# Normalising product in two instructions, longer first warming, and new instruction orders in an eight-core vision transformer kernel

**Profiler page.** The page is one execution under the profiler, slowest core; times in us unless marked ns, Lnnn a source line. Parts: engine busy times, 40 slices in busy tenths (PEclk is TensorE's granted clock), DMA queues, the critical chain, the costliest instruction groups (busy, mean ns, idle before and its releaser), DMA issues.

```text
span 510.6 us, 11291 instructions; the slowest of 8 cores (505.1 to 510.6 us)
## 1 busy us (share of the span) xinstructions
PE 495.9 (97%) x3491; PEld 440.5 (86%) x3491; DVE 339.2 (66%) x1195; ACT 394.0 (77%) x1320; POOL 245.0 (48%) x255
## 2 busy tenths in 40 slices
...
## 3 DMA queue, kind: packets, MB, share of 16 engines
...
## 4 chain that ended last, share of the span: by engine, by line
PE 87%; DMA 6%; DVE 3%; ACT 1%; issue 1%; SPq 1%; DVEq 0%; ACTq 0%
PE bank_q L1006 18%; PE bank_t L1152 11%; PE bank_q L1081 9%; PE bank_s L1130 8%; PE bank_c L1174 7%; PE bank_s L1141 7%; PE bank_c L1186 7%; PE bank_q L985 5%; PE bank_q L1017 5%; PE bank_q L1100 5%; PE bank_q L1094 4%; DMA values<-v_flow 2%; DMA values<-in_w_q 2%; DMA xrun<-in_x 2%; PE bank_q L992 1%
## 5 line engine op out<-in xcount | busy, mean ns | idle before, releaser
L1775 POOL TENSOR_TENSOR prob<-prob,by_row 99x394 f32<-99x394 f32 x160 | 146.4, 920 | 184.2 <-DVE by_row L1652 112.0
L1299 ACT ACTIVATE prob<-bank_s,by_row 99x197 f32<-99x197 f32 x192 | 79.4, 430 | 13.3 <-DVE by_row L1638 8.1
L1309 ACT ACTIVATE probt<-bank_t 99x396 f32<-99x396 f32 x160 | 75.8, 504 | 12.9 <-PE bank_t L1152 11.7
L1152 PEld LDWEIGHTS bank_t<-ident,prob 99*99 99x99 f32 x640 | 70.6, 166 | 9.4 <-issue 6.3
L1152 PE MATMUL bank_t<-ident,prob 99*99 99x99 f32 x640 | 77.0, 254 | 0.8 <-ACT probt L1309 0.6
L1769 POOL TENSOR_TENSOR ss<-ss,eps_pow 128x12 f32<-128x12 f32 (+2 forms) x26 | 59.0, 2271 | 22.7 <-DVE ss L1550 22.7
L1638 DVE TENSOR_REDUCE by_row<-bank_s 99x2 f32<-99x394 f32 x96 | 50.6, 563 | 19.9 <-PE bank_s L1141 19.5
L1630 DVE CUSTOM_DVE_ANT_0 prob<-bank_s,dist 99x197 f32<-99x197 f32 x128 | 41.0, 360 | 33.6 <-PE bank_s L1130 23.0
L1299 ACT ACTIVATE prob<-prob,by_row 99x197 f32<-99x197 f32 x128 | 57.3, 455 | 2.8 <-DVE by_row L1630 2.3
L1287 ACT ACTIVATE turned_qk<-bank_q,aff 128x197 f32<-128x197 f32 x96 | 44.2, 520 | 10.8 <-PE bank_q L1094 9.0
L1174 PE MATMUL bank_c<-probt,values 99*96 99x197 f32 (+1 forms) x256 | 50.2, 331 | 0.0
...
## 6 DMA issues: line engine op xcount, KB each, us to landing
...
```

The source lines that it names most:

```text
L1152: ins = nc.tensor.transpose(bank_t[n % BANKS_T][0:ROWS, kt_ * COLS + r * ROWS:kt_ * COLS + (r + 1) * ROWS], prob[n % 4][:, r, TILE_AT[kt_] ...
L1299: ins = nc.scalar.activation(prob[n % 4][:, r, 0:SEQ], a, ACT.Exp, bias=negmax[n % 4][:, r:r + 1], scale=-1.0 if head.att else 1.0, accum_ ...
L1309: nc.scalar.activation(probt[n % PROBTS][:, :, :].rearrange("p a n -> p (a n)"), bank_t[n % BANKS_T][0:ROWS, 0:2 * COLS], ACT.Copy).then_i ...
L1775: nc.gpsimd.tensor_tensor(pr, pr, rec[n % 4][:, :].unsqueeze(2).to_broadcast([ROWS, TILES, SEQ]), ALU.mult).then_inc(s_prob, 1)
```

**Old kernel.**

| | before |
|---|---|
| median of 3 runs, us | 513.01 (512.21 to 513.11) |
| profiled execution, us | 512.36 |
| its span on the slowest core, us | 510.6 (all cores 505.1 to 510.6) |
| TensorE busy, us | 495.9 (97%) |
| VectorE busy, us | 339.2 (66%) |
| ScalarE busy, us | 394.0 (77%) |
| GpSimd busy, us | 245.0 (48%) |
| granted TensorE clock of the cores | 0.993 to 1.000 |

**Computes.**

```python
tokens = einsum('npd,hd->nph', patches, W) + b            # 196 patches of 768 pixels, 192 wide
h = concat([class_token, tokens]) + pos_embed             # 197 rows per image

z = layernorm(h)
logits = q(z) @ k(z).T * 96 ** -0.5 + pos_bias            # 8 heads of 96
h = h + (softmax(logits) @ v(z)) @ w_o

z = layernorm(h)
q, k, v = split(z @ qkv_w + qkv_b)                        # 12 heads of 64
q = layernorm(q, q_norm_w, q_norm_b); k = layernorm(k, k_norm_w, k_norm_b)
o = softmax(q * 64 ** -0.5 @ k.T) @ v
h = h + (gates(z) * o) @ proj_w + proj_b                  # 2 shared heads, top 2 of 10 routed
```

**Patch.** normalise_qk multiplies the 24 heads of queries and keys in two instructions of 12 heads, each with its own wait for its norms, and raises its semaphore twice for each run; the turn waits for twice the value. The first warming has 20 products instead of 10. The five lists have new orders; they hold the same pieces as before (the head of four of them is shown; ACT_WORK and the rest of the others differ in the same way). In the list of loads the patches of run 1 now come before those of run 0, and the first weights (first_wv) before the patches of run 2.

```diff
 PE_WORK = """
...
-score:a0.2 qk1:0.8 tok:4.0 qk1:0.9 score:a0.3 score:a0.4 turn_p:a0.0 qk1:0.10 turn_p:a0.1 qk1:0.11 turn_p:a0.2
-mix:a0.0 score:a0.5 tok:5.0 mix:a0.1 score:a0.6 score:a0.7 turn_p:a0.3 turn_p:a0.4 score:a1.0 turn_p:a0.5
-mix:a0.2 mix:a0.3 tok:6.0 score:a1.1 mix:a0.4 turn_p:a0.6 turn_p:a0.7 mix:a0.5 score:a1.2 score:a1.3 v1:1.0
...
+score:a0.2 score:a0.3 qk1:0.8 qk1:0.9 turn_p:a0.0 score:a0.4 tok:4.0 qk1:0.10 turn_p:a0.1 tok:5.0 score:a0.5
+turn_p:a0.2 qk1:0.11 mix:a0.0 mix:a0.1 turn_p:a0.3 turn_p:a0.4 score:a0.6 score:a0.7 mix:a0.2 score:a1.0
+turn_p:a0.5 v1:1.0 tok:6.0 score:a1.1 mix:a0.3 mix:a0.4 score:a1.2 turn_p:a0.6 turn_p:a0.7 mix:a0.5 score:a1.3
...
 DVE_WORK = """
-positions:0.0 new_h:0.0 normalise1:0.0 new_h:1.0 sum_distances:0.0 sum_distances:0.1 split_lo1:0.0
-normalise1:1.0 extend_distances:0.0 w1_low:0.0 new_h:2.0 new_h:3.0 normalise1:2.0 split_lo1:1.0 normalise1:3.0
-split_lo1:2.0 w1_low:0.1 split_lo1:3.0 v_copy:0.0 w1_low:0.2 v_copy:0.1 head_means:0.0 maxes:a0.0 maxes:a0.1
...
+positions:0.0 new_h:0.0 normalise1:0.0 sum_distances:0.0 split_lo1:0.0 new_h:1.0 sum_distances:0.1 w1_low:0.0
+extend_distances:0.0 new_h:2.0 normalise1:1.0 normalise1:2.0 new_h:3.0 split_lo1:1.0 split_lo1:2.0
+normalise1:3.0 w1_low:0.1 split_lo1:3.0 v_copy:0.0 w1_low:0.2 v_copy:0.1 head_means:0.0 maxes:a0.0 maxes:a0.1
...
 SP_WORK = """
-first_tok:0.0 load_x:0.0 first_pos:0.0 load_x:1.0 first_rel:0.0 store_positions:0.0 load_x:2.0 first_wv:0.0
-load_x:3.0 move_h:0.0 load_positions:2.0 move_h:1.0 load_positions:3.0 first_wq:0.0 first_wk:0.0 move_h:2.0
-load_x:5.0 write_distances:0.0 load_positions:4.0 load_w2:0.0 read_distances:0.0 load_wp:0.0 load_w2:0.1
-load_x:4.0 move_h:4.0 load_x:6.0 load_positions:6.0 load_positions:5.0 move_h:3.0 move_bias:0.0 load_h:1.0
-move_h:5.0 load_biases:0.0 load_wo:0.0 load_x:7.0 load_h:0.0 move_h:6.0 load_positions:8.0 load_h:2.0
...
+first_tok:0.0 load_x:1.0 first_pos:0.0 load_x:0.0 first_rel:0.0 store_positions:0.0 first_wv:0.0 load_x:2.0
+load_positions:3.0 move_h:0.0 load_positions:2.0 load_x:3.0 move_h:1.0 first_wq:0.0 first_wk:0.0
+write_distances:0.0 load_positions:5.0 load_w2:0.0 read_distances:0.0 load_biases:0.0 load_x:5.0 load_w2:0.1
+move_h:2.0 load_positions:4.0 load_x:4.0 load_wo:0.0 load_wp:0.0 load_x:6.0 move_h:3.0 load_h:1.0 move_h:4.0
+load_h:0.0 load_x:7.0 move_bias:0.0 load_positions:6.0 move_h:6.0 move_h:5.0 move_v:0.0 load_positions:7.0
...
-WARM_UP = (10, 6, 16, 10)
+WARM_UP = (20, 6, 16, 10)
 KEEP_WARM = 4

@@ -1083,7 +1083,7 @@
                 elif name[0] == "ft":
                     j = name[1]
                     if j == 0:
-                        pe.wait_ge(s_qn, LAST_RUN[img] + 1)
+                        pe.wait_ge(s_qn, 2 * (LAST_RUN[img] + 1))
                     for k in (1, 0):
                         for t, row, n, at in turning(img):
                             a, rows = k * V_W + j * 128, row + n
@@ -1552,10 +1552,12 @@
             def normalise_qk(t):
 
                 n = LENGTH[t]
-                dve.wait_ge(s_qrstd, ev(t, 2, 1))
-                view = qk2[0:n, IN_RING[t], :].rearrange("p (h d) -> p h d", d=FD)
-                nc.vector.tensor_tensor(view, view, ss[0:n, t % 2, :].unsqueeze(2).to_broadcast([n, 2 * FH, FD]),
-                                        ALU.mult).then_inc(s_qn, 1)
+                for half in range(2):
+                    dve.wait_ge(s_qrstd, ev(t, 2, half))
+                    heads = slice(half * FH, (half + 1) * FH)
+                    view = qk2[0:n, IN_RING[t], :].rearrange("p (h d) -> p h d", d=FD)[:, heads, :]
+                    nc.vector.tensor_tensor(view, view, ss[0:n, t % 2, heads].unsqueeze(2).to_broadcast([n, FH, FD]),
+                                            ALU.mult).then_inc(s_qn, 1)
 
             def gate_logits(img):
```

More of the change, by code:

```diff
@@ L167 @@
[L167 to L176, removed]
@@ new lines @@
+turn_p:a1.2 turn_p:a1.3 x2t:0.0 score:a1.7 mix:a1.0 mix:a1.1 x1t:5.0 turn_p:a1.4 mix:a1.2 turn_p:a1.5 mix:a1.3
+qk2:0.0 qk2:0.1 turn_p:a1.6 qk2:0.2 x1t:6.0 mix:a1.4 mix:a1.5 turn_p:a1.7 v2:0.0 mix:a1.6 mix:a1.7 v2:0.1 v1:2.0
+qk1:2.0 out:1.0 qk1:2.1 out:2.0 qk1:2.2 qk1:2.3 score:a2.0 v1:2.1 x2t:1.0 score:a2.1 qk1:2.4 qk2:1.0 qk2:1.1
+qk2:1.2 qk1:2.5 turn_p:a2.0 qk1:2.6 qk1:2.7 score:a2.2 v2:1.0 v2:1.1 qk1:2.8 qk1:2.9 score:a2.3 x2t:2.0
+score:a2.4 v1:2.2 turn_p:a2.1 qk1:2.10 qk1:2.11 score:a2.5 v1:2.3 qk2:2.0 ft:0.0 mix:a2.0 mix:a2.1 qk2:2.1
@@ new lines @@
+turn_p:a2.2 score:a2.6 score:a2.7 turn_p:a2.3 qk2:2.2 ft:0.1 turn_p:a2.4 mix:a2.2 mix:a2.3 ft:0.2 score:f0.0
+turn_p:a2.5 tok:7.0 v2:2.0 mix:a2.4 mix:a2.5 turn_p:a2.6 turn_p:a2.7 score:f0.2 turn_p:f0.0 ft:0.3 v2:2.1
+mix:a2.6 mix:a2.7 v1:3.0 score:f0.4 turn_p:f0.1 out:3.0 turn_p:f0.2 turn_p:f0.3 ft:0.4 ft:0.5 score:f0.6
+mix:f0.0 mix:f0.2 turn_p:f0.4 turn_p:f0.5 x2t:3.0 tok:8.0 qk2:3.0 score:f0.8 qk2:3.1 turn_p:f0.6 turn_p:f0.7
+qk2:3.2 score:f0.10 mix:f0.4 mix:f0.6 v2:3.0 turn_p:f0.8 turn_p:f0.9 score:a3.0 score:a3.1 v1:3.1 v1:3.2
@@ new lines @@
+score:a3.2 turn_p:f0.10 score:a3.3 v1:3.3 turn_p:f0.11 v2:3.1 turn_p:a3.0 mix:f0.8 mix:f0.10 score:a3.4
+turn_p:a3.1 mix:a3.0 score:a3.5 ft:1.0 turn_p:a3.2 turn_p:a3.3 score:a3.6 score:a3.7 tok:9.0 mix:a3.1 x1t:7.0
+mix:a3.2 turn_p:a3.4 turn_p:a3.5 mix:a3.3 x1t:8.0 score:f1.0 mix:a3.4 turn_p:a3.6 ft:1.1 mix:a3.5 turn_p:a3.7
+proj:0.0 mix:a3.6 mix:a3.7 v1:4.0 score:f1.2 ft:1.2 out:4.0 ft:1.3 turn_p:f1.0 x1t:9.0 score:f1.4 turn_p:f1.1
+out:5.0 tok:10.0 ft:1.4 score:f1.6 turn_p:f1.2 turn_p:f1.3 x2t:4.0 tok:11.0 ft:1.5 mix:f1.0 mix:f1.2 score:f1.8
@@ new lines @@
+turn_p:f1.4 qk2:4.0 qk2:4.1 turn_p:f1.5 qk2:4.2 qk1:4.0 turn_p:f1.6 tok:12.0 qk1:4.1 turn_p:f1.7 qk1:4.2
+turn_p:f1.8 v2:4.0 score:f1.10 mix:f1.4 mix:f1.6 qk1:4.3 v2:4.1 score:a4.0 v1:4.1 qk1:4.4 qk1:4.5 score:a4.1
+turn_p:f1.9 v1:4.2 x2t:5.0 turn_p:f1.10 score:a4.2 qk1:4.6 qk1:4.7 score:a4.3 qk1:4.8 qk1:4.9 turn_p:f1.11
+score:a4.4 mix:f1.8 mix:f1.10 turn_p:a4.0 qk1:4.10 qk1:4.11 score:a4.5 v1:4.3 turn_p:a4.1 ft:2.0 score:a4.6
+qk2:5.0 qk2:5.1 turn_p:a4.2 turn_p:a4.3 score:a4.7 mix:a4.0 qk2:5.2 score:f2.0 mix:a4.1 turn_p:a4.4 turn_p:a4.5
@@ new lines @@
+proj:1.0 mix:a4.2 ft:2.1 ft:2.2 mix:a4.3 turn_p:a4.6 score:f2.2 mix:a4.4 mix:a4.5 ft:2.3 turn_p:a4.7 proj:2.0
+mix:a4.6 mix:a4.7 score:f2.4 ft:2.4 turn_p:f2.0 turn_p:f2.1 out:6.0 turn_p:f2.2 v2:5.0 v2:5.1 turn_p:f2.3
+score:f2.6 mix:f2.0 v1:5.0 turn_p:f2.4 v1:5.1 turn_p:f2.5 score:f2.8 mix:f2.2 mix:f2.4 x2t:6.0 turn_p:f2.6
+turn_p:f2.7 ft:2.5 score:a5.0 score:a5.1 qk2:6.0 qk2:6.1 turn_p:f2.8 turn_p:f2.9 score:a5.2 v1:5.2 turn_p:a5.0
+qk2:6.2 score:f2.10 mix:f2.6 mix:f2.8 turn_p:a5.1 v1:5.3 score:a5.3 turn_p:a5.2 score:a5.4 v2:6.0 v2:6.1
@@ new lines @@
+turn_p:f2.10 score:a5.5 score:a5.6 x1t:10.0 turn_p:f2.11 mix:a5.0 mix:a5.1 turn_p:a5.3 turn_p:a5.4 score:a5.7
+mix:a5.2 ft:3.0 ft:3.1 mix:f2.10 score:f3.0 ft:3.2 turn_p:a5.5 turn_p:a5.6 mix:a5.3 mix:a5.4 proj:3.0
+turn_p:a5.7 mix:a5.5 x1t:11.0 mix:a5.6 x1t:12.0 mix:a5.7 score:f3.2 ft:3.3 turn_p:f3.0 turn_p:f3.1 out:7.0
+score:f3.4 ft:3.4 out:8.0 ft:3.5 turn_p:f3.2 turn_p:f3.3 x2t:7.0 score:f3.6 mix:f3.0 mix:f3.2 v1:6.0 qk1:6.0
+turn_p:f3.4 turn_p:f3.5 score:f3.8 qk2:7.0 v2:7.0 turn_p:f3.6 v2:7.1 turn_p:f3.7 qk2:7.1 qk2:7.2 turn_p:f3.8
@@ new lines @@
+qk1:6.1 qk1:6.2 score:f3.10 mix:f3.4 mix:f3.6 qk1:6.3 qk1:6.4 score:a6.0 score:a6.1 qk1:6.5 qk1:6.6 turn_p:f3.9
+turn_p:f3.10 x2t:8.0 score:a6.2 qk1:6.7 score:a6.3 qk1:6.8 turn_p:f3.11 qk2:8.0 qk2:8.1 qk2:8.2 v2:8.0
+turn_p:a6.0 v1:6.1 mix:f3.8 mix:f3.10 qk1:6.9 score:a6.4 qk1:6.10 qk1:6.11 turn_p:a6.1 turn_p:a6.2 score:a6.5
+v2:8.1 v1:6.2 score:a6.6 v1:6.3 turn_p:a6.3 ft:4.0 score:a6.7 ft:4.1 mix:a6.0 mix:a6.1 turn_p:a6.4 mix:a6.2
+ft:4.2 turn_p:a6.5 mix:a6.3 score:f4.0 proj:4.0 turn_p:a6.6 proj:5.0 score:f4.2 turn_p:a6.7 mix:a6.4 mix:a6.5
@@ new lines @@
+ft:4.3 turn_p:f4.0 v1:7.0 mix:a6.6 mix:a6.7 score:f4.4 ft:4.4 turn_p:f4.1 turn_p:f4.2 out:9.0 score:f4.6
+turn_p:f4.3 turn_p:f4.4 ft:4.5 out:10.0 x2t:9.0 turn_p:f4.5 mix:f4.0 mix:f4.2 score:f4.8 qk2:9.0 turn_p:f4.6
+qk2:9.1 qk2:9.2 turn_p:f4.7 score:f4.10 mix:f4.4 mix:f4.6 turn_p:f4.8 v2:9.0 turn_p:f4.9 score:a7.0 score:a7.1
+turn_p:f4.10 v2:9.1 score:a7.2 score:a7.3 turn_p:f4.11 v1:7.1 turn_p:a7.0 score:a7.4 mix:f4.8 mix:f4.10
+score:a7.5 turn_p:a7.1 v1:7.2 turn_p:a7.2 score:a7.6 ft:5.0 turn_p:a7.3 v1:7.3 score:a7.7 ft:5.1 mix:a7.0
@@ new lines @@
+mix:a7.1 x2t:10.0 score:f5.0 turn_p:a7.4 turn_p:a7.5 mix:a7.2 mix:a7.3 proj:6.0 turn_p:a7.6 score:f5.2
+turn_p:a7.7 mix:a7.4 mix:a7.5 ft:5.2 ft:5.3 mix:a7.6 mix:a7.7 turn_p:f5.0 turn_p:f5.1 score:f5.4 out:11.0 ft:5.4
+turn_p:f5.2 ft:5.5 score:f5.6 qk2:10.0 turn_p:f5.3 v2:10.0 qk2:10.1 qk2:10.2 score:f5.8 v2:10.1 turn_p:f5.4
+x2t:11.0 mix:f5.0 mix:f5.2 turn_p:f5.5 qk2:11.0 qk2:11.1 turn_p:f5.6 turn_p:f5.7 score:f5.10 mix:f5.4 mix:f5.6
+qk2:11.2 ft:6.0 turn_p:f5.8 turn_p:f5.9 ft:6.1 v2:11.0 score:f6.0 turn_p:f5.10 turn_p:f5.11 mix:f5.8 mix:f5.10
@@ new lines @@
```

(90 more changed lines are left out.)

279 lines of the change are left out of this document (77 added, 202 removed).

**Forecast.** The prediction took TensorE to bound the kernel from 42 us on. Its terms, -1.0 (orders), -1.2 (warming) and +1.0 (loads), summed to -1.2 us, giving 511.8 us, range 508.5 to 515.3.

**Outcome.** Run time stayed within half a per cent, up by 0.43%.

The changed kernel takes 514.27 us against 512.21 us before (medians of 14 runs each). The ratio is 1.0043, 95% interval 1.0027 to 1.0059: slower, by 2.1 us between the medians, where 1.2 us less was forecast. The time itself lies in the range of 508.5 to 515.3 us. The medians are over all runs; the ratios, and the mean spans further on, leave out the runs in which the cores of a die ran longer at a lower granted clock (3 of the changed kernel's 14). In the profiled execution (515.62 us) the slowest core's span is 513.8 us against 510.6 us.

What follows compares the result with a forecast made beforehand.

Steps and rivals of the forecast that it cites:

- TensorE is full from 42 us on, so only the head and the idle time count: From 42 us on: TensorE busy 98.69 and 99.98 us of 100 in 100:200 and 300:400; no order shortens that work.
- The loads of the head cost 1.0 us net: Head: first embedding starts 1.0 to 2.0 us later as other patches go first; w_v issued earlier; net 1.0 us lost.
- The longer warming gives back 1.2 us: Head: ten more warm-up products take 3.2 us, fill TensorE's 2.9 us wait for the first patches, give back about 1.2 us.
- The new orders remove 1.0 us of TensorE's idle time behind the head: Behind the head: of TensorE's 2.5 us idle time in 100:200 and 470:490, the new orders save 1.0 us.
- The split is worth nothing by itself: Query-key product of 1751 ns in two: first half starts at its own norms; VectorE has slack, so worth nothing.
- The way to the other side: Head: later patches move w_q's landing by 3 us, clock falls, warming gives nothing, TensorE full behind: 515.0 us; slower 0.33.

Runs made afterwards that it cites:

- run 3: Not a follow-up kernel: a run of image patches inside the kernel; its patch load, held behind a position load, went out at 21.34 us, before at 15.95 us.

**Why the prediction was wrong.**

**The cause.** The change issues the first image patches that TensorE needs (run 0's) behind those it needs second (run 1's) and behind the position tables. The first embedding then starts at 11.1 us on the mean of the cores instead of 7.5 us. Part of this is made good: run 1's patches are now there when run 0's land, where four cores had waited 1.3 to 1.8 us between the two embeddings. The second embedding ends 2.8 us later on the mean of the cores and the first score product comes 1.2 us later (2.5 us on the latest core). That loss is carried to the end, as TensorE has next to no idle time behind it. With this exchange alone, the kernel before went from 511.15 to 514.04 us (ratio 1.0045, interval 1.0029 to 1.0062); with it alone taken out of the change, the time was 512.09 us (ratio 0.9992, interval 0.9968 to 1.0015). The full change went from 512.21 to 514.27 us, ratio 1.0043.

**"TensorE is full from 42 us on, so only the head and the idle time count": right.** From the first score product to the end both kernels take 469.2 us on the mean of the cores, though every list was reordered. That they agree within 0.1 us is in part chance: in the six other kernels the same stretch took 469.6 to 469.8 us.

**"The loads of the head cost 1.0 us net": this term failed.** The mechanism was named, the size was not. I put the start of the first embedding 1.0 to 2.0 us later and gave part of it back for an earlier load of the value weights. With the exchange alone, in the kernel before, the start was 10.9 us on the mean, 3.4 us later, and the time 2.9 us longer; in the full change the start is 3.6 us later, of which the longer warming, up to 8.5 us, has a part. Nothing was seen to come back: with the exchange undone the mean span was 507.91 us, and with all the early loads in the old order 508.06 us. On the slowest cores the load is issued 1.4 us later (2.62 us instead of 1.20 us), and its piece in the chain of waits is 9.19 us long instead of 7.75 us, so that it lands at 11.81 us instead of 8.95 us. The forecast covers the later issue and little more. The bytes now ahead of it account for the rest: 681 KB more at the 221 GB/s of the stretch 6:12 are an estimate of 3.2 us, and 2.9 us were measured. The Trainium skill, "DMA: Bandwidth & Descriptors", section "Queues, rings and completion order", says that on each DMA engine the descriptors are consumed in ring order, though a later one may finish its write before an earlier one. The traces agree with the order: the patches issued at 1.20 us took 7.75 us (run 0's, before) and 7.4 us (run 1's, after) to their landing, and those issued at 2.62 us took 9.4 us (run 1's) and 9.19 us (run 0's).

The delay also grows on its way. VectorE's new order takes run 1's bank behind a sum of distances and a split, at 19.28 us instead of 15.95 us, and the load of run 3's patches hangs on it. This second delay I had not forecast, but it was not the cause. With it undone alone, the first score product moved by 0.1 us on the mean of the cores and the mean span was still 1.3 us above that of the kernel before (513.97 us, ratio 1.0019, interval 1.0002 to 1.0036); with it left and only the exchange undone, the loss was gone. On the latest core it may be worth some tenths of a per cent while the exchange is in; the intervals leave that open.

**"The longer warming gives back 1.2 us": right in sign where the patches come late, not seen otherwise.** I took the second embedding's 2.9 us for 12 passes as the full rate. It is not: on the cores that start early the same 12 passes take 2.2 us. So I put the ten added products at 3.2 us, and they took 2.3 us (6.91 us for 40 passes, 4.63 us for 20). On the slowest core the warming ended at 8.5 us, but the patches now landed at 11.8 us: a gap of 3.5 us opened behind it, and the granted clock in 12:18 was 0.72 on four of the eight cores. The first embedding on the slowest core took 3.1 us instead of 4.1 us, the second 2.9 us as before. With the warming back at ten products the changed kernel took 516.11 us (ratio 1.0061 instead of 1.0043), the clock in 12:18 was 0.63 on its slowest core, and the first score product came 1.5 us later. So about 1 us was given back, the intervals allow from nothing to 2 us. In the old orders it looks different: the warming and the split together cost 1.0 us (ratio 1.0020, interval 1.0007 to 1.0033), where I had them at -1.2 us. I had read the wait on the slowest core alone. Four other cores start their first embedding at 6.4 to 6.6 us, and a warming that ends at 8 us holds them back; that it is this and not the split was not shown.

**"The new orders remove 1.0 us of TensorE's idle time behind the head": not seen in the traces.** They removed 0.8 us in 100:200 and added 0.9 us in 470:490, on one core each. An idle stretch of one window was taken as a stretch that an order can remove, when it can also be moved. The times leave it open: the changed kernel with its early loads in the old order had the mean span of its kernel before, while the warming and the split without the new orders cost 1.1 us of mean span. So the orders may have saved about as much, somewhere in the kernel, but the two were timed on different chips.

**"The split is worth nothing by itself": not contradicted, and not tested alone.** It adds 2.0 us of work to VectorE, which is busy for 342.5 us of 513.8 us, and TensorE's part of the kernel stayed the same within 0.1 us. It may hold some of the 1.0 us that it and the longer warming cost together in the old orders.

**The way to the other side was nearly the right story.** It had a later first load, a clock that falls with the new gap, and a full TensorE behind, at 515.0 us; 514.27 us was measured. Two of its steps missed: the warming did give something back, and the query weights (w_q) landed 2.0 us later on the slowest core (29.1 us instead of 27.1 us), not 3 us. The lower clock shows just behind the gap, in 12:18, and not in it (1.00 in 6:12). That its number lay so close owes something to chance. It had too small a chance: of the two load effects the harmful one rested on the first instruction that TensorE waits for, and should have led.
